# A two-layer attention and expert kernel: batches staggered through the second attention, routing arrays moved to PSUM, other counts of fill matmuls, and z of the first feed-forward stage made by ScalarE

## The chip, the cores and the metric

The kernel runs on one core of a Trainium2 chip. The metric is the device time of one execution in microseconds (us). Its engines are called PE (TensorE, matmuls), DVE (VectorE), ACT (ScalarE), POOL (GpSimd) and SP (SyncE, which here only starts DMAs). Three timed runs of the kernel before gave 264.97, 265.46 and 265.66 us, a median of 265.46 us.

## The reference

Two batches of 512 tokens with 128 features pass four residual blocks. Cut to what is computed:

```
x = x + xattn0(ctx, layernorm(x))      # 16 heads of 64, 77 context keys; q is scaled and shifted per head
x = x + experts0(layernorm(x))         # 8 experts, each takes its best 128 of 1024 tokens, gelu, width 512
x = x + xattn1(layernorm(x), ctx)      # one head of 128, 77 keys
x = x + experts1(layernorm(x))         # 32 experts of width 64, 4 per token, silu, plus a shared expert of 128

def _layernorm(x):  m = mean(x); v = var(x); return (x - m) / sqrt(v + 1e-5)

# experts1: how the four experts of a token are chosen
scores = sigmoid(tokens @ router_weight.T)
sfc = scores + router_bias
group_scores = top_k(sfc.reshape(T, 4, 8), 2)[0].sum(-1)     # best two of each group of 8
keep the 2 best groups; topk_idx = top_k(sfc where the group is kept else 0, 4)
topk_w = scores[topk_idx] / (sum + 1e-20) * 2.5
out = sum over the 4 of topk_w * down(silu(gate(x)) * up(x)) + shared(x)
```

## The kernel before

The 1024 tokens lie as eight tiles of 128 tokens on the 128 partitions (T = 8; TB = 4 tiles make a batch). The text of each engine is one straight queue, written by hand; engines meet only at semaphores. Nothing is reordered later, so a wait holds back everything that stands behind it on its engine. The stages follow each other in time:

- **Start** (to about 20 us): the context is normalized, keys and values are made, `M` (queries folded into keys) is built.
- **First attention** (about 20 to 80 us): `scores(i)`, `turn(i)` and `attend(i)` on PE for tile i, `submax(i)` and `sums(i)` on DVE, `exps(i)` on ACT, the normalization of the probabilities on POOL. From tile 2 on, the scores of a bank are three products (high and low parts) and a fourth product of only three contracted rows, `ones16[0:3]` times `crow`, which adds a constant (L849). PE takes scores(i) of banks 0 and 1, turn(i-2), scores(i) of bank 2, attend(i-2).
- **First experts**: z (`norm`, L1166, on DVE) is split into three bf16 parts for the gather; the logits are made from x itself and do not need z. A search of ten rounds (`SEARCH`) finds each expert's threshold (84 to 103 us), then come one-hot matrices S, the gather, eight experts, the scatter (to about 151 us).
- **Second attention** (about 150 to 173 us): both batches add the expert output to x (L1407), take statistics (L1158, L1161), POOL makes 1/sqrt(var + eps) (L434), DVE makes z (L1166), PE transposes it (`trans_half`, L775), ACT copies it (L615), PE makes scores on a bias row, DVE subtracts the maximum, ACT takes the exponential, PE transposes and multiplies with v, DVE adds the result to x (L1429), then statistics, z and transposes again. The loops run `for b in range(B)` step by step, both batches through each step.
- **Second experts** (from 173 us): 34 chunks (17 per batch, 128 hidden columns each). Step n of the loop does `gate_up(n)` (six matmuls of 512 columns), `spread(m)` (the routing weight spread over the hidden columns, one matmul) and `down_mm(m)` (three matmuls) for the chunks that the list `weigh` names. `LEAD = 6` steps pass before the first chunk is weighed, since the routing weights must be there; `CATCH_UP = 24` is the step from which every second step weighs two chunks. ACT makes silu (L729) and the high part of the weighed hidden chunk (L720), DVE multiplies silu by up (`mul_up`, L1504) and by the weight (`mul_w`, L1517), POOL makes the low part (L533), for the last five chunks DVE does (`low_last`, L1522).
- **Routing** of a batch in the second experts is a chain of small DVE instructions, `route_groups`, `route_mask`, `route_top`, `route_weights` (L1445 to L1496), all on arrays in SBUF. Those of batch 0 stand among the first `mul_up`, those of batch 1 in four blocks at steps 8, 10, 12 and 14.

`keep_clock(n, b)` issues n fill matmuls of 512 columns (L742), whose results nobody reads. `link(ins)` lets DVE wait for its own instruction.

Of the kernel before, what the change touches and what calls it, by code (L numbers as in the profile page):

```python
# [38 lines left out]
LEAD = 6  # L39
SECOND = 20  # L40
BY_DVE = 29
CATCH_UP = 24
CUT = 8

KEEP = {"start": 5, "context": 2, "softmax": 8, "search": 4, "ranks": 14, "norm2": 18, "zT": 4, "keys": 3, "norm3": 15}
NHU, NHW = LEAD + 2, 3
# [3 lines left out]
def block_kernel(nc, x, ctx, ctx_t, cols, f_pair, f_head, row, w_kv, wq_t, w_out, w1, w2, b2, l1w, gate, up, down,  # L50
                 out):
    es = ExitStack()
    with es:
# [24 lines left out]
        rwc = sb("rwc", [P, E0])  # L78

# [44 lines left out]
        crow = sb("crow", [3, H, B, J], BF16)  # L124
# [43 lines left out]
        sf = sb("sf", [P, TB, E1])  # L168
# [7 lines left out]
        r2 = sb("r2", [P, TB, E1])  # L176
# [96 lines left out]
        crow_ready = sem("crow_ready")  # L273
        zT_done = sem("zT_done")
# [16 lines left out]
        x1_ready = sem("x1_ready")  # L291
        l1k_done = sem("l1k_done")
# [4 lines left out]
        l1m_ready = sem("l1m_ready")  # L297
        mean_done = sem("mean_done")
# [4 lines left out]
        pr_ready = sem("pr_ready")  # L303
        zp_hi = sem("zp_hi")
# [33 lines left out]
        zlo_ready = sem("zlo_ready")  # L338
        x2_ready = sem("x2_ready")
# [28 lines left out]
        def _(sp):  # L368
# [9 lines left out]
            for part in range(3):  # L378
                sp.dma_start(crow[part:part + 1, :, :, :], crp[:, part, :, :]).then_inc(crow_ready, 16)
            sp.dma_start(cT[:], ctx_t).then_inc(ld["ctx_t"], 16)  # L380
# [19 lines left out]
        def _(pool):  # L400
# [123 lines left out]
            for b in range(B):  # L524
                pool.wait_ge(zhi_ready, b + 1)
                r = slice(512 * b, 512 * b + 512)
                g.tensor_tensor(z_lo[:, r], zT[:, r], z_hi[:, r].bitcast(F32), ALU.subtract).then_inc(zlo_ready, 1)
# [10 lines left out]
        def _(act):  # L538
# [102 lines left out]
            act.wait_ge(z_ready, 2 * T - 1)  # L641
# [3 lines left out]
            act.wait_ge(z_ready, 2 * T)  # L645
            a.activation(zp[:, 0, T - 1, :], z[:, T - 1, :], ACT.Copy).then_inc(zp_hi, 1)
            load_table(ACT.Gelu_apprx_tanh)

# [32 lines left out]

            for b in range(B):
                zcopy(b, 2)
            for b in range(B):
                act.wait_ge(p1s_ready, b + 1)
                a.activation(p1[:, b], p1[:, b], ACT.Exp).then_inc(p1_ready, 1)
                act.wait_ge(p1T_done, b + 1)
                a.activation(p1T[:, b], bank(3 + 3 * b, 0, TB * P, J), ACT.Copy).then_inc(p1T_ready, 1)
# [3 lines left out]
            def z_hi_copy(b):  # L692
                a.activation(z_hi[:, 512 * b:512 * b + 512], bank(b), ACT.Copy).then_inc(zhi_ready, 1)
# [41 lines left out]
        def _(pe):  # L735
# [47 lines left out]
            for k in range(3):  # L783
                pe.wait_ge(kT_ready, k + 1)
                for h2 in range(2):
                    r = slice(DH * h2, DH * h2 + DH)
                    for c in range(3 * k, min(3 * k + 3, PAIRS)):
# [341 lines left out]
            for n in range(len(weigh)):  # L1129
                if n == SECOND:  # L1130
                    weights(1)
                if n < B * CHS:
                    gate_up(n)
# [475 lines left out]
```

## Time and profile before

| | |
|---|---|
| timed runs, median (lowest to highest) | 265.46 us (264.97 to 265.66) |
| profiled execution, device time | 265.29 us |
| its span, first to last instruction | 263.6 us |
| busy: PE, DVE, ACT, POOL | 90%, 73%, 44%, 41% of the span |
| instructions | 4556 |

The span is 1.69 us shorter than the execution's own time; what lies around it is start and end. A matmul's recorded end is modelled and overlaps the next one, so the distance between starts is what a matmul costs. Some matmul records are missing. A busy PE may be busy with fill matmuls. The profile gives each wait the engine and line that released it.

### The profile page before, as it was taken

To read this page: it belongs to the slowest core of one execution; us is meant where nothing else is said; L and a number is where in the kernel's file an instruction comes from. 1 tells how busy PE (TensorE), PEld (TensorE's weight loads), DVE (VectorE), ACT (ScalarE), POOL (GpSimd) and SP (SyncE) were. 2 spreads that over 40 slices of the span, in tenths; PEclk is the share of its full clock that TensorE was granted. 3 is DMA by queue.
4 is the path that set the end of the run, shared out by engine and by line. 5 is a ranking of instruction groups with operands and counts; after the bars stand their busy time and mean duration, and the time that the engine had idled before them with its cause. 6 is when DMAs were issued, how large, how long until landed. Compare 5 with 4: busy or idle time off the path is not lost. (4 is left out here: it accounts for less than half of the span.)

```text
span 263.6 us, 4556 instructions
## 1 busy us (share of the span) xinstructions
PE 237.0 (90%) x1643; PEld 172.5 (65%) x1646; DVE 192.1 (73%) x572; ACT 114.8 (44%) x210; POOL 107.9 (41%) x119
## 2 busy tenths in 40 slices
PE   4899998999999667999899998896999889999984
PEld 1685676777787223567899856374776567777763
DVE  1798899988876887970544676879699975475674
ACT  2048562664446610254633305272554345545550
POOL 6152776877861002039400030430355354575720
PEclk9999999999999999999999999999999999999999
DMA  6708080000007800000000000000000000001001
GB/s 205 221 19 281 0 338 2 0 2 1 1 2 256 382 2 0 2 0 2 1 2 2 0 0 2 1 0 0 0 4 0 1 0 2 0 0 40 2 0 40
DMA packets 5342, 11.98 MB, mean 45 GB/s; under 512 B 559, under 2 KB 4169, under 8 KB 4681
## 3 DMA queue, kind: packets, MB, share of 16 engines
q1 hardware_dynamic: 5029, 10.65, 11.5%
q10 hardware_dynamic: 292, 1.05, 1.2%
q8 instruction: 13, 0.21, 0.3%
q14 instruction: 8, 0.07, 0.1%
HBM read 11.16 MB, written 0.52 MB: 44 GB/s over the span
## 5 line engine op out<-in xcount | busy, mean ns | idle before, releaser
L533 POOL TENSOR_TENSOR hw_lo<-region,hw_hi 128x512 fp32r<-128x512 f32 x29 | 37.2, 1296 | 40.4 <-ACT hw_hi L720 40.4
L729 ACT ACTIVATE region<-ps 128x512 f32<-128x512 f32 x34 | 20.4, 600 | 35.1 <-PE ps L1081 28.5
L1517 DVE TENSOR_TENSOR region<-region,ps 128x512 f32<-128x512 f32 x32 | 21.5, 686 | 17.7 <-PE ps L1105 9.8
L742 PE MATMUL ps<-ones 128*128 128x512 bf16 x109 | 28.0, 395 | 3.2 <-POOL ones L421 3.2
L1504 DVE TENSOR_TENSOR region<-region,ps 128x512 f32<-128x512 f32 x34 | 23.0, 681 | 1.4 <-PE ps L1081 1.3
L720 ACT ACTIVATE hw_hi<-region 128x512 fp32r<-128x512 f32 x34 | 20.8, 625 | 6.7 <-DVE region L1517 5.5
L879 PE MATMUL ps<-U,region 128*128 128x128 f32 x160 | 19.9, 279 | 0.2 <-ACT region L606 0.2
L485 POOL TENSOR_TENSOR region<-region,rc 128x1024 f32<-128x1024 f32 x8 | 15.3, 1918 | 11.2 <-DVE rc L1267 11.2
L879 PEld LDWEIGHTS ps<-U,region 128*128 128x128 f32 x160 | 18.5, 192 | 1.3 <-issue 0.4
L1116 PE MATMUL ps<-hw_hi,dn_lo 128*128 128x512 f32 x34 | 18.3, 537 | 0.0
L742 PEld LDWEIGHTS ps<-ones 128*128 128x128 bf16 x109 | 10.0, 100 | 12.4 <-POOL ones L421 3.2
L433 POOL TENSOR_SCALAR veps<-mv 128x4 f32<-128x4 f32 (+2 forms) x7 | 1.6, 233 | 40.1 <-DVE mv L1161 36.2
L1079 PE MATMUL ps<-z_hi,up_hi 128*128 128x512 f32 x34 | 13.9, 409 | 4.4 <-DVE region L1504 4.4
L659 ACT ACTIVATE region<-ps 128x1024 bf16<-128x1024 bf16 x8 | 8.3, 1034 | 18.8 <-PE ps L954 18.8
L606 ACT ACTIVATE region<-ps 128x512 f32<-128x512 f32 x16 | 8.7, 596 | 16.9 <-PE ps L866 16.9
L1255 DVE TENSOR_REDUCE mx<-ps 128x12 f32<-128x924 f32 (+1 forms) x16 | 12.5, 779 | 2.9 <-PE ps L849 2.9
L1119 PE MATMUL ps<-hw_lo,dn_hi 128*128 128x512 f32 x34 | 13.6, 399 | 0.9 <-DVE hw_lo L1522 0.9
L673 ACT ACTIVATE wk<-ps,cl 128x128 f32<-128x128 f32 x32 | 9.3, 384 | 11.6 <-PE ps L982 11.6
L1079 PE MATMUL ps<-z_hi,gate_hi 128*128 128x512 f32 x34 | 14.1, 413 | 0.0
L1117 PE MATMUL ps<-hw_hi,dn_hi 128*128 128x512 f32 x34 | 13.4, 394 | 0.0
L1001 PE MATMUL ps<-yp,region 128*128 128x128 bf16 x192 | 12.0, 219 | 1.4 <-DVE yp L1404 1.4
L1081 PE MATMUL ps<-z_hi,up_lo 128*128 128x512 f32 x34 | 13.3, 390 | 0.0
(263 smaller groups left out, 582.0 us busy)
## 6 DMA issues: line engine op xcount, KB each, us to landing
w1s<-in_w_dram SPq DMA_DIRECT2D x1, 2048.0 KB, 8.3
w2s<-in_w_dram SPq DMA_DIRECT2D x1, 2048.0 KB, 12.8
dn<-in_down_dram SPq DMA_DIRECT2D x1, 1088.0 KB, 7.0
gs<-in_gate_dram SPq DMA_DIRECT2D x1, 1088.0 KB, 5.0
us<-in_up_dram SPq DMA_DIRECT2D x1, 1088.0 KB, 7.5
wk<-in_w_kv_dram ACTq DMA_DIRECT2D x1, 512.0 KB, 4.7
wqT<-in_wq_t_dram SPq DMA_DIRECT2D x1, 512.0 KB, 7.1
xs<-in_x_dram ACTq DMA_DIRECT2D x1, 512.0 KB, 7.3
```

The lines of the kernel that those rows point to most:

```text
L485: g.tensor_tensor(pn[:, s, 0:H * JM].rearrange("p (h j) -> p h j", h=H), pe_[:, s, :, 0:JM], rc1[:, s].unsqueeze(2).broadcast_to([P, H, JM ...
L533: g.tensor_tensor(hw_lo[:, n % 3, :], hidden(n), hw_hi[:, n % 3, :].bitcast(F32), ALU.subtract)\
L720: a.activation(hw_hi[:, n % 3, :], hidden(n), ACT.Copy).then_inc(hwhi_ready, 1)
L729: a.activation(sg[:, n % 2, :], bank(n % 2), ACT.Silu).then_inc(sg_ready, 1)
L742: mm(bank(b), ones16[:], ones16[:].unsqueeze(1).broadcast_to([P, 4, P]), start=True, stop=True)
L879: ins = mm(bank(6 + s, 0, P), pT[:, s, c, :], U[:, b, c, :], start=(c == 0), stop=(c == NC - 1))
L1079: mm(to, hi[:, w], z_hi[:, r], start=True, stop=False)
L1116: mm(bank(6), dn_lo[:, w], hw_hi[:, k, :], start=(c == 0), stop=False)
L1117: mm(bank(6), dn_hi[:, w], hw_hi[:, k, :], start=False, stop=False)
L1119: mm(bank(6), dn_hi[:, w], hw_lo[:, k, :], start=False, stop=(c == CH)).then_inc(dn_done, 1)
L1504: v.tensor_tensor(hu[:, n % NHU, :], sg[:, n % 2, :], bank(2 + n % 2), ALU.mult).then_inc(hu_ready, 1)
L1517: v.tensor_tensor(hw[:, m % NHW, :], hu[:, n % NHU, :], bank(4 + m % 2), ALU.mult).then_inc(hw_ready, 1)
```

## The change

**Second attention.** The two batches go through it staggered instead of in step. The transposes read x itself (`turn_x2`) and no longer z; the mean is taken out by a centred weight (`l1qc`, made in the first attention), and the factor 1/sqrt(var + eps) is applied by DVE to the scores (`scores_of`), which also adds the bias row. ACT subtracts the maximum inside the exponential and sums it (`accum_out`). The z of batch 0 is made before the last statistics of batch 1. `z_hi` of a half is copied before `zT`, and DVE instead of POOL makes the low part of batch 0; chunk 0 starts with its high parts (`first_high`), its low part follows (`first_low`).

**Second experts.** `LEAD` is 9, `CATCH_UP` 20, the ring of `mul_up` outputs is 12 long; `hw` and `yT` have SBUF of their own. Routing is cut in ten pieces: five for batch 0 stand before the first `mul_up`, five behind the first five, those of batch 1 one per step from step 9. Most routing arrays lie in PSUM bank 7.

**First attention.** The three-row products stand ahead of the others of their banks (L849 before), on other partition rows for banks 1 and 2 (two more DMAs on SP, ahead of four loads); the `digits` constants are made at tile 0 instead of tile 2; four DVE instructions for `l1qc` and `bq_b` come at tile 4. In the start, the two row halves of the M products alternate.

**First experts.** DVE no longer makes z; ACT does, pair by pair, in the search.

**Fill.** 113 fill matmuls for 109; those of the second attention and behind it number 48 for 44.

On DVE, in the second attention, from the exponentials' sums on (`p` are probabilities, `xs` is x, `st` and `mv` statistics). Before:

```order
L1424 TENSOR_REDUCE sm<-p 128x4
L1425 RECIPROCAL sm<-sm 128x4
L1429 SCALAR_TENSOR_TENSOR xs<-ps,sm,xs 128x128 x4
L1158 BN_STATS st<-xs 128x6 x4
L1161 BN_AGGR mv<-st 128x2 x4
L1424 TENSOR_REDUCE sm<-p 128x4
L1425 RECIPROCAL sm<-sm 128x4
L1429 SCALAR_TENSOR_TENSOR xs<-ps,sm,xs 128x128 x4
L1158 BN_STATS st<-xs 128x6 x4
L1161 BN_AGGR mv<-st 128x2 x4
L1166 TENSOR_SCALAR z<-xs,mv,rstd 128x128 x8
L1445 TENSOR_TENSOR sf<-sc,rw 128x128
```

The same place on DVE now:

```order
L1492 RECIPROCAL sm<-sm 128x4
L1496 SCALAR_TENSOR_TENSOR xs<-ps,sm,xs 128x128 x4
L1225 BN_STATS st<-xs 128x6 x4
L1228 BN_AGGR mv<-st 128x2 x4
L1492 RECIPROCAL sm<-sm 128x4
L1496 SCALAR_TENSOR_TENSOR xs<-ps,sm,xs 128x128 x4
L1233 TENSOR_SCALAR z<-xs,mv,rstd 128x128 x4
L1225 BN_STATS st<-xs 128x6 x4
L1228 BN_AGGR mv<-st 128x2 x4
L1518 TENSOR_TENSOR z_lo<-zT,z_hi 128x512
L1233 TENSOR_SCALAR z<-xs,mv,rstd 128x128 x4
L1539 TENSOR_TENSOR ps<-sc,rw 128x128
```

The sums (L1424) are gone, the first half of z has moved ahead of the second statistics, and the subtraction for `z_lo` is new.

On PE, between the last fill of the second attention and chunk 2 (`lw` is the router, `z_hi`, `z_lo` the parts of z, `ones` fill). Before, the first chunk's products stand behind both transposes and both router products:

```order
L742 MATMUL ps<-ones 128x512 x15
L775 MATMUL ps<-ident,z 128x128 x4
L742 MATMUL ps<-ones 128x512 x4
L775 MATMUL ps<-ident,z 128x128 x4
L1063 MATMUL ps<-lw,zT 128x32 x8
L1079 MATMUL ps<-z_hi,gate_hi 128x512
L1080 MATMUL ps<-z_lo,gate_hi 128x512
```

Now:

```order
L798 MATMUL ps<-ident,z 128x128 x4
L765 MATMUL ps<-ones 128x512 x3
L1140 MATMUL ps<-z_hi,gate_hi 128x512
L1141 MATMUL ps<-z_hi,gate_lo 128x512
L1140 MATMUL ps<-z_hi,up_hi 128x512
L1141 MATMUL ps<-z_hi,up_lo 128x512
L1090 MATMUL ps<-lw,zT 128x32 x4
L1144 MATMUL ps<-z_lo,gate_hi 128x512
L1144 MATMUL ps<-z_lo,up_hi 128x512
L765 MATMUL ps<-ones 128x512 x3
L798 MATMUL ps<-ident,z 128x128 x4
```

Chunk 0 and the router of batch 0 stand between the two transposes; behind the rows shown follow chunk 1, the router of batch 1 and eight fill matmuls.

On DVE, in the first attention, after the scores of tile 0 (`mx` maxima, `region` the shifted scores). Before:

```order
L1259 TENSOR_TENSOR region<-ps,mx 128x308
L1294 TENSOR_TENSOR rwc<-ps,lw 128x8
L1266 TENSOR_REDUCE sm<-region 128x16
L1267 RECIPROCAL rc<-sm 128x16
L1255 TENSOR_REDUCE mx<-ps 128x12
```

Now:

```order
L1326 TENSOR_TENSOR region<-ps,mx 128x308
L1362 TENSOR_SCALAR digits<-digit_i 128x7 x10
L1365 MEMSET best 128x128
L1367 TENSOR_TENSOR rwc<-ps,lw 128x8
L1333 TENSOR_REDUCE sm<-region 128x16
```

The ten shifts and the memset stand ahead of the sum of tile 0; before, they stood behind the scores of tile 2.

The core of the diff:

```diff
-LEAD = 6
+LEAD = 9
-CATCH_UP = 24
+CATCH_UP = 20
-KEEP = {... "norm2": 18, "zT": 4, "keys": 3, "norm3": 15}
-NHU, NHW = LEAD + 2, 3
+KEEP = {... "x2": 2, "raw": 3, "exp1": 8, "exp2": 6, "keys": 3, "norm3": 9, "zhi": 3,
+        "norm4": 3, "silu": 8}
+NHU, NHW = LEAD + 3, 3
 # SP
+            sp.wait_ge(crow_ready, 16 * 3)
+            for k in (1, 2):
+                sp.dma_start(crow[32 * k:32 * k + 3, h0:h0 + HB[k], :, :], crow[0:3, h0:h0 + HB[k], :, :])
 # ACT, first experts
-            a.activation(zp[:, 0, 0:T - 1, :], z[:, 0:T - 1, :], ACT.Copy)
+            for q in range(4):
+                for t in range(2 * q, 2 * q + 2):
+                    a.activation(z[:, t, :], xs[:, t, :], ACT.Identity, bias=nmr[:, t:t + 1], scale=rstd[:, t:t + 1])
+                a.activation(zp[:, 0, 2 * q:2 * q + 2, :], z[:, 2 * q:2 * q + 2, :], ACT.Copy).then_inc(zp_hi, 1)
 # ACT, second attention
-                a.activation(p1[:, b], p1[:, b], ACT.Exp).then_inc(p1_ready, 1)
+                for t in range(TB):
+                    ins = a.activation(p1[:, b, t, :], p1[:, b, t, :], ACT.Exp, bias=sm4[:, b, 0, t:t + 1],
+                                       accum_out=sm4[:, b, 1, t:t + 1])
 # PE, scores(i)
+                if i >= 2:
+                    pe.wait_ge(sub_done, 2 * i - 1 if 0 in banks else 2 * i)
+                    for k in banks:
+                        constants(k, True)
 # DVE, second attention
+            add_moe(0)
+            stats_of(0, x2_ready, 1)
+            add_moe(1)
+            scores_of(0)
+            stats_of(1, x2_ready, 2)
+            scores_of(1)
+            attended(0)
+            stats_of(0, x3_ready, 1)
+            attended(1)
+            norm_of(0)
+            stats_of(1, x3_ready, 2)
...
+            norm_of(1)
 # DVE, routing
-                link(v.tensor_tensor(gg[:, 0], gg[:, 0], gg[:, 1], ALU.add))
+                link(v.tensor_tensor(gg[:, 0], ggp[:, 0], gg[:, 1], ALU.add))
-            ROUTE = [route_groups, route_mask, route_top, route_weights]
+            ROUTE = [route_bias, route_sums, route_better, route_mask, route_top, route_ties, route_chosen, route_total,
+                     route_weights, route_parts]
+            for piece in ROUTE[:5]:
+                piece(0)
+            for n in range(len(weigh)):
...
+                if n < 5:
+                    ROUTE[5 + n](0)
+                if LEAD <= n < LEAD + len(ROUTE):
+                    ROUTE[n - LEAD](1)
```

## Rows read from the trace of the kernel before

**Rows 1.** The page, granted clock in 40 slices of the span, tenths.

```profile
PEclk9999999999999999999999999999999999999999
```

**Rows 2.** Windows: stretch, length, busy us (count) of PE, PEld, DVE, ACT, POOL, clock, DMA.

```profile
38.50:74.00 35.50, 34.36 (x229) 26.77 (x229) 31.58 (x59) 16.91 (x29) 27.38 (x20) 1.00 0.02 8
```

**Rows 3.** Waits, PE, 184.84 to 255 us: waiting line, releaser, us in all, times, longest.

```profile
PE ps L1079 <- DVE region L1504: 2.0, 3, 1.1
```

**Rows 4.** Timeline, scores of tile 3, bank 0: start, us, instruction, count, idle before.

```profile
38.85 0.37 PE L847 MATMUL ps<-M_lo,zq_hi 128*128 128x462 f32 x1
39.06 0.38 PE L848 MATMUL ps<-M_hi,zq_lo 128*128 128x462 f32 x1
39.37 0.37 PE L849 MATMUL ps<-crow,ones 3*128 3x462 bf16 x1
```

**Rows 5.** Timeline of the first attention, tiles 0 to 4.

```profile
27.22 1.44 DVE L1266 TENSOR_REDUCE sm<-region 128x16 f32<-128x1232 f32 x1 [1.20 <-ACT region L597]
27.68 1.27 POOL L460 TENSOR_TENSOR zq_lo<-zT,zq_hi 128x512 fp32r<-128x512 f32 x1
...
29.95 1.12 DVE L1259 TENSOR_TENSOR region<-ps,mx 128x924 f32<-128x924 f32 x1
...
32.15 0.48 PE L846 MATMUL ps<-M_hi,zq_hi 128*128 128x462 f32 x1
...
37.76 4.09 DVE L1298 TENSOR_SCALAR digits<-digit_i 128x7 int32<-128x7 int32 x10
...
46.14 0.45 PE L846 MATMUL ps<-M_hi,zq_hi 128*128 128x462 f32 x1 [0.96 <-DVE region L1259]
```

**Rows 6.** Timeline and list of DMAs: the load of `lw` and its first reader.

```profile
18.38 0.57 SPq L381 DMA_DIRECT2D lw<-in_l1w_dram  x1
...
25.54 0.29 PE L885 MATMUL ps<-lw,minus_mean 128*128 128x8 f32 x2
...
lw<-in_l1w_dram SPq DMA_DIRECT2D x1, 212.0 KB, 2.9
```

**Rows 7.** Timeline of the second attention.

```profile
151.11 0.87 DVE L1158 BATCH_NORM_STATS2 st<-xs 128x6 f32<-128x128 f32 x4
...
152.80 1.04 POOL L434 TENSOR_TENSOR rstd<-veps,neghalf 128x4 f32<-128x4 f32 x1
...
156.24 0.60 ACT L615 ACTIVATE zT<-ps 128x512 f32<-128x512 f32 x1 [9.10 <-PE ps L775]
...
162.65 1.13 DVE L1429 SCALAR_TENSOR_TENSOR xs<-ps,sm,xs 128x128 f32<-128x128 f32 x4 [0.78 <-PE ps L1050]
...
168.07 1.08 DVE L1166 TENSOR_SCALAR z<-xs,mv,rstd 128x128 f32<-128x128 f32 x4
...
172.62 0.29 DVE L1445 TENSOR_TENSOR sf<-sc,rw 128x128 f32<-128x128 f32 x1 [1.87 <-ACT sc L697]
```

**Rows 8.** Timeline, start of the second experts.

```profile
174.29 0.19 PEld L1079 LDWEIGHTS ps<-z_hi,gate_hi 128*128 128x128 f32 x1
...
174.85 1.14 ACT L729 ACTIVATE region<-ps 128x512 f32<-128x512 f32 x2
...
175.65 0.19 PEld L1079 LDWEIGHTS ps<-z_hi,gate_hi 128*128 128x128 f32 x1
...
184.84 0.19 PEld L1079 LDWEIGHTS ps<-z_hi,gate_hi 128*128 128x128 f32 x1
```

**Rows 9.** Timeline, one routing instruction in batch 0 and in batch 1.

```profile
175.18 0.23 DVE L1460 TENSOR_TENSOR gg<-gg 128x64 f32<-128x64 f32 x1
...
197.18 1.30 POOL L533 TENSOR_TENSOR hw_lo<-region,hw_hi 128x512 fp32r<-128x512 f32 x1 [0.49 <-ACT hw_hi L720]
...
197.20 1.36 DVE L1460 TENSOR_TENSOR gg<-gg 128x64 f32<-128x64 f32 x1
```

**Rows 10.** Timeline, DVE on 128 columns, one input from PSUM.

```profile
129.13 0.28 DVE L1397 TENSOR_TENSOR y<-ps,b2s 128x128 f32<-128x128 f32 x1
```

**Rows 11.** Timeline, the first five fill matmuls of the program.

```profile
3.24 2.31 PE L742 MATMUL ps<-ones 128*128 128x512 bf16 x5 [3.24 <-POOL ones L421]
```

More of the change, by code:

```diff
@@ L38 @@
 CHS = CH + 1
-LEAD = 6
+LEAD = 9
 SECOND = 20
 BY_DVE = 29
-CATCH_UP = 24
+CATCH_UP = 20
 CUT = 8
-KEEP = {"start": 5, "context": 2, "softmax": 8, "search": 4, "ranks": 14, "norm2": 18, "zT": 4, "keys": 3, "norm3": 15}
-NHU, NHW = LEAD + 2, 3
+KEEP = {"start": 5, "context": 2, "softmax": 8, "search": 4, "ranks": 14, "x2": 2, "raw": 3, "exp1": 8, "exp2": 6, "keys": 3, "norm3": 9, "zhi": 3,
+        "norm4": 3, "silu": 8}
+NHU, NHW = LEAD + 3, 3
 EPS = 1e-5
@@ L523, in _ @@
                     ln(TB * b, TB * b + TB, 5 + 2 * k + b).then_inc(ln_rstd, 1)
[L524 to L527, printed above, removed]
+            pool.wait_ge(zhi_ready, 2)
+            g.tensor_tensor(z_lo[:, 512:], zT[:, 512:], z_hi[:, 512:].bitcast(F32), ALU.subtract).then_inc(zlo_late, 1)
             for n in range(BY_DVE):
@@ L722, in _ @@
             for n in range(len(weigh)):
+                if n == 3:
+                    z_hi_copy(1)
                 if n in (LEAD, SECOND):
@@ L784, in _ @@
                 pe.wait_ge(kT_ready, k + 1)
-                for h2 in range(2):
-                    r = slice(DH * h2, DH * h2 + DH)
-                    for c in range(3 * k, min(3 * k + 3, PAIRS)):
+                last = min(3 * k + 3, PAIRS) - 1
+                for c in range(3 * k, last + 1):
+                    for h2 in range(2):
+                        r = slice(DH * h2, DH * h2 + DH)
                         ins = mm(bank(3 + k if h2 == 0 else [6, 0, 1][k], BJ * (c - 3 * k), BJ), wqT[r, c, :],
                                  kT[r, c].rearrange("p b j -> p (b j)"), start=True, stop=True)
-                    ins.then_inc(m_done, 1)
+                        if c == last:
+                            ins.then_inc(m_done, 1)
             pe.wait_ge(ld["wv"], 16)
@@ L835, in scores, with constants @@
                     pe.wait_ge(zqlo_ready, b + 1)
+                def constants(k, first):
+                    nh, h0, at = HB[k], sum(HB[:k]), 32 * k if first else 0
+                    r = slice(at, at + 3)
+                    return mm(bank(k, 0, nh * J).rearrange("p (h j) -> p h j", h=nh), ones16[r, :],
+                              crow[r, h0:h0 + nh, b, :], start=first, stop=not first)
+                if i == 2:
+                    pe.wait_ge(crow_moved, 16 * 2)
+                if i >= 2:
+                    pe.wait_ge(sub_done, 2 * i - 1 if 0 in banks else 2 * i)
+                    for k in banks:
+                        constants(k, True)
                 for k in banks:
                     nh, h0 = HB[k], sum(HB[:k])
-                    if i > 0 and k != 1:
+                    if i == 1 and k != 1:
                         pe.wait_ge(sub_done, 2 * i - 1 if k == 0 else 2 * i)
@@ L1064, in _ @@
                 ins.then_inc(rl_done, 1)
-            pe.wait_ge(gate_split, 2)
-            pe.wait_ge(esel_ready, 3)
+            turn_x2(0)
+            keep_clock(KEEP["raw"], 6)
+            raw_scores(0)
+            turn_x2(1)
+            raw_scores(1)
+            keep_clock(KEEP["exp1"], 6)
+            turn_probs(0)
+            keep_clock(KEEP["keys"], 6)
+            attend_1(0)
+            keep_clock(KEEP["exp2"], 6)
+            turn_probs(1)
+            keep_clock(KEEP["keys"], 6)
+            attend_1(1)
+            keep_clock(KEEP["norm3"], 6)
+            trans_half(0, 6, T + 4)
             def weights(b):
@@ L1094, in gate_up, with first_high, first_low @@
                 by_parts(bank(2 + n % 2), up_hi, up_lo, c, b).then_inc(u1_done, 1)
+            def first_high(to, hi, lo):
+                w, r = slice(0, P), slice(0, 512)
+                mm(to, hi[:, w], z_hi[:, r], start=True, stop=False)
+                mm(to, lo[:, w], z_hi[:, r], start=False, stop=False)
+            def first_low(to, hi):
+                return mm(to, hi[:, 0:P], z_lo[:, 0:512], start=False, stop=True)
             def spread(n):
@@ L1404, in _, with add_moe @@
                 v.tensor_tensor(yp[:, s, 2], y3[:], yp[:, s, 1], ALU.subtract).then_inc(yp_ready, 1)
-            for b in range(B):
+            def add_moe(b):
                 dve.wait_ge(sc_done, 2 * (E0 - 1) + b + 1)
```

275 lines of the change are left out of this document (151 added, 124 removed).

## The prediction

> **What bounds the kernel now.** I read the clock row first, then the windows, then PE's waits, then the timelines of the places that change. The granted clock reads 9 in every slice, the top of its scale [rows 1], so nothing is to be won there, only lost. From 38.5 to 74 us PE is busy for 34.36 of 35.50 us [rows 2]: the first attention is bound by PE's own queue, save for a wait of 0.96 us at 46.14 [rows 5]. The second attention (150.4 to 173 us) is a chain over DVE, POOL, ACT and PE in which each waits for the last; fill matmuls keep PE busy in it. In the second experts PE has real work again. It takes up chunk 2 at 175.65 and chunk 6 only at 184.84 [rows 8], 9.2 us for four chunks that at 1.36 us each (174.29 to 175.65) are 5.4 us of work, plus about 0.4 us of weight transposes. Behind that it waits another 2.0 us for `mul_up`, three times, while the routing of batch 1 runs on DVE [rows 3].
>
> **First attention, the three-row products: 0.2 us per tile less.** Two products in a row start 0.21 us apart (38.85 to 39.06), but the three-row product behind them starts 0.31 us after the last [rows 4]. I count 0.10 us for each change between the two kinds. Before, scores(i) of banks 0 and 1 change four times; with both three-row products first, twice: 0.2 us per tile, six tiles, 1.2 us. Bank 2 has its one product either way. The bounds: nothing, if the change costs at the new places what it costs now, and 0.4 us per tile, 2.4 us, if the second of two such products hides in the first, as they lie on different rows. The Trainium skill, TensorEngine Tiling (Array Packing), Key Properties, says that switching the tiling mode drains TensorE and that different tiles work in parallel. By it the upper bound would be the value. No row here shows two such products side by side, so I stay with 1.2 us.
>
> **First attention, the moved constants: 1.7 us lost at tile 2, 1.2 us won at tile 4.** The ten shifts of seven numbers take 4.09 us [rows 5] because POOL subtracts beside them. At tile 0 they meet the same pair of POOL subtractions, the last of them from 27.68 to 28.95. So DVE comes to the sum of tile 0 at about 29.9 instead of 27.22, 2.7 us late. The first difference of tile 1 (29.95 plus 1.12, so 31.07) ends at 33.8, and PE, which before took up the scores of tile 2 at 32.15 [rows 5], starts at 33.85: 1.7 us late. What was late stays late until tile 4. There the shifts no longer stand before DVE's sum of tile 2, and the wait at 46.14 with its run-up, 1.16 us, is not needed. With the 0.2 us won at each of tiles 2 and 3 PE takes up the scores of tile 4 at 46.2, 0.1 us late. Tiles 4 to 7 then win 0.2 us each. The four new DVE instructions at tile 4 (under 1 us, and up to 1.9 us behind a POOL copy) are hidden, for DVE has over 1 us per tile to spare. Sum for this stage: 1.2 - 1.7 + 1.16, 0.7 us won; bounds -0.7 and +1.9 us.
>
> **Edits at nothing.** The M products of the start alternate row halves, but DVE, not PE, is late there. SP sends two more DMAs ahead of `lw`, 18.38 plus about 3.2 us, plus 2.9 us to land: 24.5 us, before its reader at 25.54 [rows 6]; each us beyond that margin of 1.0 us is lost whole. z by ACT (eight copies and four splits, about 4.4 us) lies in the search, where ACT is mostly idle; what it makes for DVE still comes some 2 us before DVE asks, and that margin is the cover. The centred weight, the wider `c1` and `bq_b` stand beside the search.
>
> **Second attention.** I walk from 150.4 us, with the lengths of [rows 7]: statistics 1.3 us for a batch with their second half, 1/sqrt 1.04 us plus 0.3 us, an ACT copy 0.60 us, the addition to x 1.13 us, z 1.08 us; a semaphore 0.1 us. Scores of batch 0 are raw at 153.9, scaled at 155.4 (four instructions of about 0.23 us and a reduction of 0.48 us). ACT's four exponentials with sums: no row shows one with `accum_out`; between 0.25 and 0.5 us each, I take 0.3, so 156.7. The eight fill matmuls behind the raw scores of batch 1 last until 157.7, so they end last, by 1 us: turned at 158.2, attended at 160.1, x of batch 0 ready at 161.3, statistics 162.6, 1/sqrt 164.0. Batch 1's x is ready at 164.8, and z of batch 0 is made 164.8 to 165.9. It was 168.07 before [rows 7]: 3.2 us earlier. What is late next: the statistics of batch 1 stand behind it, POOL's 1/sqrt ends at 168.6 and holds DVE's `z_lo` until then, so z of batch 1 ends at 170.4 (before 170.75), only 0.35 us earlier. The routing of batch 0 starts then, 170.5 instead of 172.62 [rows 7], and its first five pieces (4.1 us by the same instructions before) end at 174.6.
>
> PE makes chunks 0 and 1 between the transposes, done at 173.4; ACT's table load for silu stands behind the sigmoid of batch 1 as before, so the first silu is at 174.85 to 175.45, where it was [rows 8], and the eight fill matmuls end before it. From there DVE alternates `mul_up` (0.65 us) and a routing piece (0.95, 0.97, 1.05, 0.6, 0.85 us): chunk 5 is multiplied at 183.8. PE's up products of chunk n wait for `mul_up` of n-2; this carries PE through chunk 7 by 184.6. At 184.6 it takes up chunk 8, where before it took up chunk 6 at 184.84 with the weight transposes done. Two chunks (2.72 us) less 0.4 us of transposes plus 0.24 us: **2.6 us won**.
>
> **Routing arrays in PSUM: 2.0 us won.** One addition of 64 columns takes 0.23 us in batch 0 and 1.36 us in batch 1, where it starts 0.02 us after POOL's subtraction of 1.30 us and ends just behind it [rows 9]. The instructions so held add up to some 3.5 us, and blocks of up to 3.5 us between two `mul_up` make PE wait 2.0 us in three places [rows 3]; with the refilling some 3 us from 184.84 to the last chunk. Now each step has one piece of at most 1.05 us, with at most one input from SBUF beside POOL: 1.2 us of `mul_w` and `mul_up` and the piece stay under PE's ten matmuls of a step (2.3 us). Only steps 9 and 10, with seven matmuls, leave some 0.8 us. I take 2.0 of 3 us; bounds 0.5 and 3 us. By the Trainium skill, VectorE: DVE Perf Modes, section on the TRN2 errata, an instruction from PSUM pays 120 cycles where one from SBUF pays 58, about 65 ns more: an estimate of 1 us on the routing of batch 0, and 261.3 us in all. The trace disagrees: 128 columns take 0.28 us with an input from PSUM [rows 10] and 0.29 us from SBUF (172.62 in [rows 7]). What no row shows is a DVE instruction that writes PSUM; between nothing and 0.1 us each, I take nothing.
>
> **Tail: 0.2 us lost.** `weigh` puts 20 matmuls instead of 16 behind the last chunk's up product, so that product ends 0.9 us earlier and the rest is 1.1 us longer, held by DVE's low parts.
>
> **Sum.** 0.7 + 2.6 + 2.0 - 0.2 is 5.1 us: 265.29 becomes 260.2 us for a profiled execution (span 258.5). The median of the runs is 0.17 us above that execution; I predict **260.3 us**.
>
> **Rivals.** A: the gains don't add up. The first attention gives nothing or loses (constants pay as before, `lw` late), ACT's exponentials take 0.5 us, and DVE's pieces hold PE at steps 9 to 18: -0.7 + 2.1 + 0.7 - 0.2, 1.9 us, 263.5 us. For it: DVE is then late everywhere by less than 1 us. Against: all its pieces are short. B: more than forecast, three-row products in parallel (2.4 for 1.2 us) and no wait left in the second experts (3 for 2 us): 258.1 us. For it: they lie on different rows; against: no row shows it. C, slower: the clock falls. From 173.4 us on PE has gaps behind every `mul_up`, and the fill is cut from 18 and 15 in a row to 8 and 9. At the lower level five fill matmuls take 2.31 us, 0.42 us apart [rows 11], at the upper 0.227 [rows 8]: 0.19 us for each matmul. 27 of them eat the whole gain, that is the point from which it decides; 16 us at the lower level hold 38, 7.2 us: 267.5 us. Against: PE's gaps at 176 to 184 us were longer before and the clock stayed [rows 1].
>
> **How the numbers follow.** Forecast (258.9 to 261.8) 0.60; A (261.8 to 264.7) 0.22; B (below 258.9) 0.10; C 0.05, slower; within 0.8 us of before 0.03. A measurement here tells 0.3% (0.8 us) from no change. Faster 0.92, same 0.03, slower 0.05. The range, 258.0 to 263.4 us, leaves out half of B, the far part of A, and C.
>
> **What would show it.** Right: z of batch 0 made 3 us earlier, chunk 8 taken up near 184 us of the old time, routing instructions of batch 1 all under 0.5 us, no PE wait over 0.5 us behind step 10, starts of the scores 6.2 us apart, a stall near tile 2. Wrong: a wait for `lw` on PE, scores 6.4 us apart, fill matmuls on the path for over 1 us, DVE instructions on PSUM longer than 0.35 us for 128 columns, or a clock row below 9.

## The result, and the profile after

The changed kernel takes 257.79 us (median of four runs, 257.63 to 258.06); the kernel before took 265.53 us beside it. The ratio is 0.9707, with a 95% interval from 0.9686 to 0.9728, so 7.7 us faster. I had forecast 260.3 us with a range down to 258.0. The direction was right, the size was not: the time lies 0.2 us below the range and 0.3 us below the 258.1 us of rival B. The profiled execution took 257.84 us, its span is 256.1 us (before 263.6).

Stages by the starts of the same instructions in both traces:

| place | before, us | after, us | gained so far |
|---|---|---|---|
| first scores on PE (L844) | 19.96 | 20.49 | -0.5 |
| scores of tile 2 | 32.15 | 34.35 | -2.2 |
| expert output added to x, batch 0 | 150.39 | 149.00 | 1.4 |
| z of batch 0 in the second attention | 168.07 | 163.37 | 4.7 |
| first silu | 174.85 | 173.03 | 1.8 |
| chunk 6 taken up by PE | 184.84 | 180.03 | 4.8 |
| last up product begins its last third | 254.11 | 245.48 | 8.6 |
| end | 263.6 | 256.1 | 7.5 |

The first line is no part of the change. Four kernels whose code is the same up to there (the changed one, e1, e2 and e3 below) started their first three-row product at 21.43, 20.86, 20.51 and 21.49 us. Up to 0.4 us of this is the first load: DVE takes up the context at 5.26 us in the changed kernel and at 4.88 in e2. Most of the rest arises in the sixteen products with `wk` that follow at about 9 us. They take 4.43 us in the changed kernel and in e3, 3.63 and 3.69 us in e1 and e2, and the profile gives a granted clock of 1.00 for all four. Why they differ stays open. The alternated row halves of the M products are not the cause: the 0.5 us is there before them, and DVE copies M in 1.75 us (1.76 before).

From the last transposes of the first attention (75.91 us before, 74.50 after) to the addition of the expert output the gain stays at 1.4 us: the first experts, with z made by ACT, neither won nor lost anything.

The page of the changed kernel, granted clock in 40 slices, has the same row of nines as [rows 1]. Its timeline of PE at the scores of tile 2, and the same product at tiles 6 and 7 (start, us, instruction, count, idle before):

```profile
34.35 0.38 PE L865 MATMUL ps<-crow,ones 3*128 3x462 bf16 x2 [1.61 <-DVE region L1326]
34.66 0.48 PE L884 MATMUL ps<-M_hi,zq_hi 128*128 128x462 f32 x1
...
58.12 0.37 PE L865 MATMUL ps<-crow,ones 3*128 3x462 bf16 x2
...
64.05 0.37 PE L865 MATMUL ps<-crow,ones 3*128 3x462 bf16 x2
...
74.50 1.09 PE L904 MATMUL ps<-ident,region 128*128 128x128 f32 x8 [0.68 <-POOL region L501]
```

Two three-row products together take 0.37 us, as long as one alone took [rows 4]. From 58.12 to 64.05 is 5.93 us for a tile; before, the same distance was 6.4 us (three-row products at 53.37 and 59.78 us). The wait of 1.61 us is the stall at tile 2 that was forecast as 1.7. The last row is new: with shorter tiles PE waits for POOL's normalization ahead of the last transposes.

Windows of the changed kernel in the second experts (stretch, length, busy us of PE, PEld, DVE, ACT, POOL, clock, DMA):

```profile
171.00:183.45 12.45, 12.41 (x53) 8.37 (x53) 10.17 (x31) 6.80 (x12) 1.29 (x1) 1.00 0.00 1
183.45:204.00 20.55, 20.55 (x93) 15.27 (x92) 17.70 (x59) 10.85 (x19) 9.51 (x8) 1.00 0.00 1
204.00:212.00 8.00, 8.00 (x39) 5.96 (x38) 6.07 (x14) 3.94 (x7) 4.71 (x4) 1.00 0.01 2
```

The profile lists no wait of PE in these stretches, where it had waited three times for `mul_up` [rows 3]. Recorded ends overlap, so the starts say more. While DVE routes batch 1, chunks of ten matmuls are taken up 2.30 us apart, from 189.98 to 206.08 us, without an exception. In the routing of batch 0 something is still lost: from chunk 2 (173.65 us) to chunk 6 (180.03 us) are 6.4 us for 5.5 us of work, where it had been 9.2 us. The instruction that was stretched to 1.36 us [rows 9] starts here 0.16 us into a subtraction of POOL, and keeps its 0.23 us:

```profile
192.08 1.30 POOL L544 TENSOR_TENSOR hw_lo<-hw,hw_hi 128x512 fp32r<-128x512 f32 x1 [0.95 <-ACT hw_hi L741]
...
192.24 0.23 DVE L1554 TENSOR_TENSOR gg<-ps,earlier 128x64 f32<-128x64 f32 x1
```

### The profile page after: what moved, and what is told of

The parts are those of the page before. It is cut to its first block, busy times and chain, and to the rows that moved or that the text cites. A ratio compares the mean times of both kernels' runs of the same rounds, so it can differ in the third digit from the quotient of the medians.

```text
span 256.1 us, 4581 instructions
## 1 busy us (share of the span) xinstructions
PE 233.5 (91%) x1643; PEld 173.5 (68%) x1646; DVE 184.2 (72%) x566; ACT 119.6 (47%) x235; POOL 106.4 (42%) x118
## 4 chain that ended last, share of the span: by engine, by line
PE 75%; DVE 16%; POOL 2%; issue 2%; DMA 2%; ACT 1%; DVEq 0%; POOLq 0%
PE ps L1122 6%; PE ps L917 6%; PE ps L1124 6%; PE ps L1123 6%; PE ps L765 5%; PE ps L1040 4%; PE ps L1000 4%; PE ps L1170 3%; PE ps L904 3%; PE ps L1155 3%; PE ps L1167 3%; PE ps L1168 3%; PE ps L1031 3%; DVE cmp L1408 2%; PE ps L884 2%
## 5 line engine op out<-in xcount | busy, mean ns | idle before, releaser
L544 POOL TENSOR_TENSOR hw_lo<-hw,hw_hi 128x512 fp32r<-128x512 f32 x28 | 35.8, 1295 | 30.6 <-ACT hw_hi L741 30.6
L1627 DVE TENSOR_TENSOR hw<-region,ps 128x512 f32<-128x512 f32 x32 | 21.4, 686 | 16.6 <-PE ps L1155 13.6
L765 PE MATMUL ps<-ones 128*128 128x512 bf16 x113 | 29.7, 394 | 3.2 <-POOL ones L434 3.2
L1614 DVE TENSOR_TENSOR region<-region,ps 128x512 f32<-128x512 f32 x34 | 23.1, 682 | 3.6 <-PE ps L1124 2.3
L741 ACT ACTIVATE hw_hi<-hw 128x512 fp32r<-128x512 f32 x32 | 19.2, 624 | 1.8 <-DVE hw L1627 1.8
L917 PE MATMUL ps<-U,region 128*128 128x128 f32 x160 | 19.2, 275 | 0.2 <-ACT region L617 0.2
L1122 PE MATMUL ps<-z_hi,up_hi 128*128 128x512 f32 x33 | 13.3, 404 | 0.0
L1326 DVE TENSOR_TENSOR region<-ps,mx 128x924 f32<-128x924 f32 (+1 forms) x16 | 12.8, 800 | 0.5
## 6 DMA issues: line engine op xcount, KB each, us to landing
w2s<-in_w_dram SPq DMA_DIRECT2D x1, 2048.0 KB, 12.9
```

Of the source, the lines that this page charges most:

```text
L544: g.tensor_tensor(hw_lo[:, n % 3, :], hidden(n), hw_hi[:, n % 3, :].bitcast(F32), ALU.subtract)\
L741: a.activation(hw_hi[:, n % 3, :], hidden(n), ACT.Copy).then_inc(hwhi_ready, 1)
L765: mm(bank(b), ones16[:], ones16[:].unsqueeze(1).broadcast_to([P, 4, P]), start=True, stop=True)
L917: ins = mm(bank(6 + s, 0, P), pT[:, s, c, :], U[:, b, c, :], start=(c == 0), stop=(c == NC - 1))
L1122: mm(to, hi[:, w], z_hi[:, r], start=True, stop=False)
L1614: v.tensor_tensor(hu[:, n % NHU, :], sg[:, n % 2, :], bank(2 + n % 2), ALU.mult).then_inc(hu_ready, 1)
```

## The experiments

All medians are of timed runs; the kernel before was run beside each group: 265.85 us (e1 to e4), 265.87 (e5 to e8), 265.53 (e9 to e12), 265.55 (e13, e14). From e5 on most kernels start from e4, the best so far. Each run also has a mean granted clock. In 11 of the 36 runs of the kernel before in these groups it is 0.991 or 0.992, and those took 266.4 to 267.2 us, about 1 us more than the others; where in the kernel it fell is not known. So where a kernel's runs fall in two groups by this clock, a median hides it, and the groups are given below.

### The first attention: e1 to e4

**e1_rows_together**: the products ahead of banks 0, 1 and 2 all on rows 0 to 2.

```diff
-nh, h0, at = HB[k], sum(HB[:k]), 32 * k if first else 0
+nh, h0, at = HB[k], sum(HB[:k]), 0
```

> The changed kernel, but the two three-row products that stand ahead of banks 0 and 1 read the same partition rows 0 to 2 (bank 2 too). Theory 1 (the two run side by side because they lie on different rows): they start 0.2 us apart again, each of tiles 2 to 7 is 0.2 to 0.28 us longer (starts of the scores 6.15 to 6.2 us apart instead of 5.94), 1.2 to 1.7 us in all: 259.0 to 259.5 us. Theory 2 (only the fewer changes between the two kinds of product pay): nothing changes, 257.8 us.

**e2_three_row_last**: each three-row product last in its bank again.

```diff
-                    for k in banks:
-                        constants(k, True)
...
-                    if i < 2:
-                        ins = constants(k, False)
+                    ins = constants(k, False)
```

> The changed kernel, but each three-row product stands behind the three others of its bank again, on rows 0 to 2, as in the kernel before. Theory 1 (0.48 us per tile came from this order): starts of the scores 6.4 us apart, 2.5 to 2.9 us slower, 260.3 to 260.7 us. Theory 2 (the shorter tiles have another cause, such as the moved constants on DVE): the distance stays under 6.2 us and the time under 259.3 us.

e1: 258.72 us (ratio 0.9723, 0.9694 to 0.9752). e2: 260.95 us (0.9795, 0.9764 to 0.9826). PE in e1, tiles 4 and 5:

```profile
47.57 0.57 PE L865 MATMUL ps<-crow,ones 3*128 3x462 bf16 x2
48.07 0.48 PE L884 MATMUL ps<-M_hi,zq_hi 128*128 128x462 f32 x1
...
53.72 0.57 PE L865 MATMUL ps<-crow,ones 3*128 3x462 bf16 x2
```

On the same rows the two take 0.57 us instead of 0.37: they follow each other. A tile is 6.14 us. In e2 a tile is 6.40 us (47.75 to 54.16). So of the 0.46 us per tile, 0.20 come from the two running side by side and 0.26 from two changes fewer between the kinds of product, 0.13 each, where I had read 0.10. By the distances theory 1 holds in both. The times fit less well. The median of e1 is only 0.9 us above the changed kernel, 0.3 us below theory 1's range, where the lengths of the tiles give 1.2. The median of e2 is 3.2 us above it, 0.25 us over theory 1's range, and three of its four runs have a mean clock of 0.993; the fourth, at 1.0, took 259.92 us. The trace of e1 (its only run of four at a low mean clock, 0.992) and that of e2 show the granted clock at 0.50 for 3.4 us behind the same wait of 1.61 us that the changed kernel has at tile 2.

**e3_digits_tile2** and **e4_digits_at_start**: the ten shifts and the memset back at tile 2, or made while DVE waits for the first load.

```diff
 # e4, POOL and DVE, at the start
+            g.iota(digit_i[:], [[1, NM]], base=1, channel_multiplier=0).then_inc(digit_ready, 1)
...
+            dve.wait_ge(digit_ready, 1)
+            for k in range(SEARCH):
+                ins = v.tensor_scalar(digits[:, k, :], digit_i[:], 3 * (SEARCH - 1 - k), None, ...)
```

> The changed kernel with the ten shifts and the memset of DVE back at tile 2. Theory 1 (my step: at tile 0 they cost 1.6 us of stall, at tile 2 they cost a wait at tile 4): PE takes up the scores of tile 2 about 1.6 us earlier, a wait of 1 to 1.5 us comes back at tile 4 or 5 because PE now goes through a tile in 5.94 us and DVE has less slack, so the end lies within 0.5 us of 257.8 us. Theory 2 (the place costs nothing at tile 2 since DVE has slack there): 256.2 us.

> The changed kernel with the ten shifts and the memset made in the first 5 us, where DVE waits for the context (POOL's iota stands ahead of its long memset). Theory 1 (the shifts at tile 0 are what holds the scores of tile 2 for 1.6 us, and nothing else is late there): 1.3 to 1.6 us faster than the changed kernel, 256.2 to 256.5 us, and no wait for DVE at tile 2 over 0.3 us. Theory 2 (POOL's low parts, which end at 29.4 us, or the start of the tiles hold it as well): less than half of that, 257.1 us or more.

e3: 259.5 us (0.9741, 0.9711 to 0.977), slower than both theories had it. e4: **255.9 us (0.9612, 0.959 to 0.9635)**, 1.9 us faster than the changed kernel, a little more than theory 1 had it. PE in e3:

```profile
32.72 0.38 PE L865 MATMUL ps<-crow,ones 3*128 3x462 bf16 x2
...
38.67 0.37 PE L865 MATMUL ps<-crow,ones 3*128 3x462 bf16 x2
...
46.72 0.37 PE L865 MATMUL ps<-crow,ones 3*128 3x462 bf16 x2 [2.04 <-DVE region L1326]
...
54.25 0.37 PE L865 MATMUL ps<-crow,ones 3*128 3x462 bf16 x2
```

and e3's windows behind that wait:

```profile
44.00:46.00 2.00, 0.68 (x7) 0.48 (x5) 1.93 (x4) 0.00 (x0) 1.47 (x1) 1.00 0.00 0
...
48.00:50.00 2.00, 2.00 (x9) 1.77 (x8) 1.97 (x3) 0.06 (x1) 1.04 (x2) 0.50 0.00 0
50.00:52.00 2.00, 2.00 (x11) 1.42 (x10) 1.82 (x2) 1.52 (x4) 2.00 (x2) 0.67 0.00 0
```

From its own start e3 reaches tile 2 1.7 us earlier than the changed kernel (11.2 against 12.9 us behind the first three-row product). At tile 4 DVE is then 2.1 us late, since PE goes through a tile faster than before, and 1.6 us more go in the next tile (7.53 us for 5.94), where the granted clock is at half, its lower level of 1.2 GHz. That fall is what no theory had. It does not explain the whole time: the two runs of e3 at a mean clock of 0.993 took 259.7 and 259.8 us, the two at 0.998 and 1.0 still 259.3 and 259.0, where 1.7 us won and 2.1 us lost would give 258.2. This stays open. In e4 every tile from 2 on is 5.94 us.

### The routing: e5 to e7

On top of e4. **e5_arrays_in_sbuf**: ten pieces, arrays in SBUF. **e6_four_blocks**: arrays in PSUM, the pieces of batch 1 in four blocks. **e7_sbuf_and_blocks**: both.

```diff
 # e5, e7
-            sf, r3p, r2p = held_in_psum(0), held_in_psum(P), held_in_psum(2 * P)
+            sf, r3p, r2p = sfs[:], r3s[:], r2s[:]
 # e6, e7
-                if LEAD <= n < LEAD + len(ROUTE):
-                    ROUTE[n - LEAD](1)
+                for piece in {LEAD + 2: ROUTE[0:2], LEAD + 4: ROUTE[2:4], LEAD + 6: ROUTE[4:7], LEAD + 8: ROUTE[7:10]}.get(n, []):
+                    piece(1)
```

> The kernel with the constants at the start (255.9 us), the routing still cut into ten pieces, but all its arrays in SBUF. Theory 1 (PSUM matters: an instruction with both inputs in SBUF waits out a POOL subtraction of 1.3 us): in batch 1 single routing instructions take 1.0 to 1.36 us again and PE waits at some steps from 9 on, 0.5 to 1.5 us slower, 256.4 to 257.4 us. Theory 2 (the fine cut alone does it): the held instructions stay under PE's step of 2.3 us, within 0.3 us of 255.9 us.

> The kernel with the constants at the start (255.9 us), arrays in PSUM, but the pieces of batch 1 in four blocks (2, 2, 3 and 3 pieces at steps 11, 13, 15 and 17) as before. Theory 1 (PSUM is what removed PE's waits): blocks of at most 2.5 us next to 1.2 us of products, PE waits under 0.5 us in all, 255.9 to 256.3 us. Theory 2 (the fine cut is what removed them): waits for the up product's buffer of 0.5 to 1 us at two or three steps, 256.9 to 257.9 us.

> The kernel with the constants at the start (255.9 us), routing arrays in SBUF and the pieces of batch 1 in four blocks, so as before the change. Theory 1 (my third term stands, and is 3 us and not 2): 2.5 to 3.5 us slower, 258.4 to 259.4 us, PE waiting three or four times for the up product's buffer. Theory 2 (the gain behind step 6 came from the longer ring and the other LEAD): under 1 us slower, below 256.9 us. If e5 and e6 each cost little and this one much, the two parts stand in for each other.

e5: **264.4 us** (0.9945, 0.9921 to 0.997). e6: **255.91 us** (0.9624, 0.9599 to 0.965). e7: 258.76 us (0.9732, 0.9703 to 0.9762). So PSUM is worth 2.9 us with four blocks, and the fine cut with PSUM nothing (e6 against e4). In SBUF the fine cut costs 5.6 us more than four blocks, far beyond both theories. DVE in e5, with the POOL subtraction that holds the first of these:

```profile
191.46 1.29 POOL L547 TENSOR_TENSOR hw_lo<-hw,hw_hi 128x512 fp32r<-128x512 f32 x1 [0.95 <-ACT hw_hi L744]
...
191.56 1.26 DVE L1557 TENSOR_TENSOR gg<-ggs,earlier 128x64 f32<-128x64 f32 x1
...
194.57 1.16 DVE L1564 SCALAR_TENSOR_TENSOR sfs<-gm,sfs 128x128 f32<-128x128 f32 x1
...
197.46 1.17 DVE L1573 TENSOR_TENSOR r<-sfs,top 128x128 f32<-128x128 f32 x1
...
200.26 1.27 DVE L1579 TENSOR_TENSOR_SCAN r3s<-scan_keep,r2s 128x128 f32<-128x128 f32 x1
...
203.09 1.34 DVE L1586 SCALAR_TENSOR_TENSOR r3s<-r,r2s 128x128 f32<-128x128 f32 x1
```

The starts are 2.8 to 3.0 us apart: each step now meets one POOL subtraction and so takes longer on DVE than PE's ten matmuls (2.3 us). DVE becomes the bound for these steps, and the weights of batch 1 come late, as the waits of PE in e5 show:

```profile
PE ps L1118 <- DVE wp L1609: 2.8, 1, 2.8
PE ps L1125 <- DVE region L1617: 2.3, 4, 0.9
```

The clock row of its page shows a fall behind them. All six runs of e5 have a mean clock of 0.990 to 0.993, so the fall is part of the 8.5 us that e5 lies above e4 and of the 5.6 us above e7; how much was not separated:

```profile
PEclk9999999999999999999999999999999988999999
```

### The second attention: e8 to e11

On top of e4. **e8_in_step**: z of batch 0 behind the last statistics of batch 1. **e10_in_step_filled**: the same with 15 fill matmuls ahead of the z transposes.

```diff
-            norm_of(0)
             stats_of(1, x3_ready, 2)
+            norm_of(0)
+            norm_of(1)
 # z_lo of batch 0
-            norm_of(1)
 # e10
-"norm3": 9
+"norm3": 15
```

> The kernel with the constants at the start (255.9 us), but z of batch 0 is made behind the last statistics of batch 1, as before the change, and DVE's low part of batch 0 behind both z. Theory 1 (the staggering carries the second term): chunk 0 starts 1 us later and the time rises by 0.7 to 1.2 us, 256.6 to 257.1 us. Theory 2 (the first silu hangs on batch 1: its z, transposes, router, sigmoid and the table load behind it): z of batch 1 comes 1 us earlier, while POOL's 1/sqrt runs beside z of batch 0; the time is 255.3 to 256.2 us.

> As e8_in_step, with 15 instead of 9 fill matmuls ahead of the first z transposes, so that PE does not wait 1.66 us there. Theory 1 (e8 lost 2.8 us because the clock fell for 7 us behind that wait, and the order of the two batches is worth little): the clock row reads 9 throughout and the time is 255.5 to 256.3 us. Theory 2 (the staggering itself is worth over 0.7 us): 256.6 us or more with a clock that does not fall.

e8: median 258.68 us (0.9725, 0.9665 to 0.9784), but no run took that. Two took 257.14 and 257.39 us at a mean clock of 0.999 and 1.0, two 259.97 and 260.04 us at 0.985. e10: 257.09 us (0.9668, 0.9631 to 0.9706), theory 2, and the same as the first two runs of e8. So the staggering is worth 1.2 us (theory 1 of e8, at the end of its range), with or without the six fill matmuls, and the fall of the clock another 2.7 us in the runs that have it. The trace of e8 is of such a run. Its PE:

```profile
163.67 0.66 PE L799 MATMUL ps<-ident,z 128*128 128x128 f32 x4 [1.66 <-DVE z L1234]
...
165.53 0.63 PE L1142 MATMUL ps<-z_hi,gate_lo 128*128 128x512 f32 x1
165.96 0.63 PE L1141 MATMUL ps<-z_hi,up_hi 128*128 128x512 f32 x1
```

and its windows:

```profile
164.00:168.00 4.00, 3.96 (x17) 2.97 (x15) 1.81 (x5) 1.08 (x2) 0.04 (x1) 0.64 0.01 2
168.00:172.00 4.00, 4.00 (x14) 2.64 (x15) 2.87 (x24) 0.50 (x2) 0.00 (x0) 0.51 0.00 0
```

PE waited 1.66 us, then its clock was at half for nearly 7 us, with the real products of chunk 0 in them, 0.43 us apart instead of 0.23. In e10 the wait is 0.37 us and the clock stays.

**e9_lead_6**: LEAD 6, CATCH_UP 24, the ring of `mul_up` outputs 9 long. **e11_no_fill_norm4**: `"norm4": 3` becomes 0.

> The kernel with the constants at the start (255.9 us) with LEAD 6 and CATCH_UP 24, the ring 9 long. The routing weights of batch 0 are there at 179.4 us in its trace, PE's step 5 ends at 178.2 us. Theory 1 (the later first weighing belongs to the gain of the second experts' start): PE waits 1.2 us for the weights at step 5, the tail is 0.2 us shorter; 256.7 to 257.3 us. Theory 2 (the lead is worth nothing once no piece holds PE): 255.6 to 256.2 us.

> The kernel with the constants at the start (255.9 us) without the three fill matmuls ahead of the transposes of the second z. z is ready at 166.46 us there and the transposes start at 167.13 us. Theory 1 (these fills are on the path to the first silu): silu and chunk 2 start 0.5 to 0.6 us earlier, 255.3 to 255.5 us. Theory 2 (the first mul_up hangs on DVE's routing, or the clock falls): no gain, 255.8 us or more.

e9: 257.05 us (0.9663, 0.9624 to 0.9701), theory 1: PE waits 1.2 us ahead of the transposes of the weights, and the clock holds. e11: 255.57 us (255.25 to 255.74; 0.9609, 0.9564 to 0.9654). In its trace the first silu comes 5.33 us behind the start of the second z instead of 5.89, and the span is 0.6 us shorter; the ratios of e11 and e4 do not tell the two apart.

### The parts in the kernel before, and the tail: e12 to e14

**e12_before_three_row_first**: the kernel before with the order and rows of the three-row products of the changed one. **e14_before_two_edits**: with the shifts at the start as in e4 as well. **e13_catch_up_16**: e11 with CATCH_UP 16.

> The kernel before with the one edit of the three-row products: from tile 2 on they stand first, on rows of their own. Theory 1 (PE takes 0.46 us less per tile, but DVE's wait at tile 4 grows from 0.96 to about 2 us, as in e3): 1.3 to 1.9 us faster than before, and up to 1 us less than that where the clock falls behind the longer wait. Theory 2 (the edit carries its whole 2.8 us by itself): 2.5 us or more faster, 263.0 us or less.

> The kernel before with the three-row products first on rows of their own and the ten shifts and the memset made in the first 5 us. Theory 1 (e12 gained nothing because DVE's wait at tile 4 grew and the clock fell behind it): no wait for DVE over 0.3 us, no fall of the clock, 2.8 us for the products and 1.2 us for the wait: 261.3 to 261.8 us. Theory 2 (a new limit, POOL or DVE, takes part of it): starts of the scores over 6.1 us apart, 262.5 us or more.

> As e11_no_fill_norm4 (255.6 us), with CATCH_UP 16: nine instead of seven steps weigh two chunks, so that fewer of them are left behind the last up product. Theory 1 (my fourth term: what stands behind the last up product waits for DVE's low parts): the tail is up to 0.9 us shorter while the last spread comes 0.9 us later, and the waits of 1 us there go; 254.8 to 255.4 us. Theory 2 (the work is the same and the chain from product to low part to down product then stands bare at the end): 255.6 us or more.

e12: 265.4 us (0.9968, 0.994 to 0.9996), almost nothing. Its ten runs fall in two groups: 263.35, 263.46 and 263.72 us with a mean clock of 0.997 and more, and seven from 265.22 to 265.89 with 0.990 to 0.994. PE in e12:

```profile
46.53 0.38 PE L846 MATMUL ps<-crow,ones 3*128 3x462 bf16 x2 [2.07 <-DVE region L1278]
```

and a window behind it:

```profile
48.00:50.00 2.00, 2.00 (x8) 1.68 (x8) 1.97 (x3) 0.00 (x0) 1.03 (x2) 0.50 0.00 0
```

The wait of 0.96 us has grown to 2.07, which takes 1.1 us of the 2.8 won, and the clock takes the rest in most runs. e14: 262.19 us (0.987, 0.9842 to 0.9898), 3.4 us faster; its tiles are 5.94 us apart and no wait for DVE is left. It lies 0.4 us above theory 1, and PE's new wait for POOL (0.47 us, as at 74.50 above) is of that size. e13: 256.59 us (0.9658, 0.9625 to 0.9691), 1.0 us slower than e11, theory 2. PE waits in e13 behind 220 us:

```profile
PE ps L1168 <- DVE yT L1640: 1.1, 1, 1.1
PE ps L1171 <- DVE hw_lo L1635: 0.9, 1, 0.9
```

The first is for the copy of batch 0's sum, which must be out of its bank before the next batch's first down product.

## Why the prediction was off, point by point

The sum had 5.1 us, the two profiled spans differ by 7.5. Stage by stage the first attention gave 0.7 us more than forecast, the second attention with the start of the experts 0.6, the routing arrays 1.1, and the tail nothing more. The step that failed first is the price of the three-row products; the second is the discount on the arrays in PSUM.

- **Three-row products, 1.2 us forecast.** This is the first mis-sized term. The upper bound, 2.4 us, was right in kind: two products on different rows do run side by side (e1). By the lengths of the tiles (0.46 to 0.48 us each, six tiles) the edit is worth 2.8 us: 0.26 us per tile for two changes where I had counted 0.20, and 0.20 us for running side by side where I had put nothing. The rule of the Trainium skill, TensorEngine Tiling (Array Packing), Key Properties, that different tiles work in parallel would have given this bound; e1 agrees with it, 0.37 us for two on different rows and 0.57 us on the same. I had weighed it down since no row showed such a pair.
- **Moved constants, 1.7 us lost and 1.16 won.** The loss is right to 0.1 us (e3 reaches tile 2 1.7 us earlier). The gain is right in the sum from before to after, where the old wait with its run-up is what goes. Unseen was how the two edits lean on each other: with the faster tiles alone the wait grows to 2.1 us, which takes 1.1 us of the 2.8, and in seven of ten runs of e12 the fall of the clock behind it takes the rest. A better step would have been to ask how long DVE's late sum holds a PE that has become faster. The stage won 1.9 us from its own start (1.4 plus the 0.5 lost in the start), forecast 0.7. The tiles' 2.8 us less 1.7 and with 1.16 more make 2.3. The trace has 2.5 us just ahead of PE's wait for POOL at 74.50 (the transposes before it start at 71.89 before and 69.91 after, and the 0.5 us of the start), and 1.9 behind it; that wait I had not seen coming. The lower bound of this stage was added up wrongly: with nothing for the products it is -1.7 + 1.16, so -0.5 and not -0.7, and rival A's time is 0.2 us too high.
- **Second attention and start of the experts, 2.6 us forecast.** Right in its chain: z of batch 0 at 163.37 us, to which I had come (164.8 less the 1.4 us already won). Exponentials with sums start 0.34 us apart (0.3 taken). Wrong where I put a loss: POOL's 1/sqrt did not hold DVE's `z_lo`, so routing began at 168.22 instead of 169.1. Chunk 8 was taken up at 182.77 us, 184.2 on the old clock, where 184.6 was forecast. Two chunks (2.72 us) and 0.7 us less 0.2 us for the weight transposes behind it make 3.2 us. e10 puts 1.2 us of it on the staggering, e9 1.2 us on the later first weighing (with the longer ring). The other 0.8 us no run isolates. The first silu hangs on batch 1, not on z of batch 0: of the 4.7 us won there 1.8 are left at the silu.
- **Arrays in PSUM, 2.0 us forecast.** The second mis-sized term: 2.9 us by e7 and 3.1 us by subtraction (7.5 less 1.4 and 3.2, plus 0.2). The upper bound of 3 us was the right value, since no wait was left. I had also given the fine cut a part in it; e6 shows that it has none. That I took nothing extra for an instruction on PSUM was right: 128 columns take 0.29 us with input and output in bank 7 (180.34 us), and 0.30 us in the first that writes there (168.22 us). The price that the Trainium skill states in VectorE: DVE Perf Modes, section on the TRN2 errata, shows in none of them.
- **Tail, 0.2 us lost.** Right: the last up product ends 0.9 us earlier by its place and the rest is 1.1 us longer. Moving more chunks ahead makes it worse (e13).
- **Edits at nothing.** Right. `lw` was issued at 22.01 us and landed 2.8 us later, 1.2 us ahead of its reader at 26.06; PE did not wait for it.
- **Signs.** The distance of the scores is 5.94 us and not 6.2. A PE wait over 0.5 us behind step 10 came once, 0.6 us for DVE's low part (L1632) near the end.
- **Rivals.** B came true on both of its points. It got 0.10 because I had each of its two bounds as unlikely on its own, and the range stopped half way into it; in both terms the discount from the upper bound rested on no row. That B's 258.1 us lies so near the measured time is partly luck: of the 1.6 us more from the three-row products only 0.7 were left behind the stage, and the second attention gave 0.6 us that B did not have. C named the right risk at the wrong size: the clock did fall, in other kernels, behind a single wait of PE of 1.6 to 2.1 us. Its price per matmul holds, though [rows 11] could not show it as a matter of the granted clock, which the profile gives as 1.00 there; e8's products at 0.50 are 0.43 us apart. The changed kernel has a wait of 1.61 us at tile 2 and kept a mean clock of 0.998 or more in all four runs, while e1 lost it behind the same wait in one run of four and e2 in three. What tells them apart stays open.

## What to carry to other kernels

Two products of a few rows, each on rows of its own, ran in the time of one here, and they were cheapest next to each other (e1, e2). Before an edit that makes one engine faster, look for the wait that will grow with it, and move independent work into the first idle microseconds: that alone gave 1.9 us more (e4). While POOL streams from SBUF, put DVE's small arrays in PSUM before thinking of how to cut the work; the finer cut in SBUF only met POOL more often (e5). And look at the single runs before you read a median: e8 and e12 each have two groups, 2.7 and 2 us apart.

## What the runs showed of the hardware

- Two three-row products on different rows: 0.37 us for both; on the same rows 0.57 us; a change between three-row and 128-row products costs 0.13 us (0.26 us per tile for two, e2 against e1).
- Behind one wait of PE of 1.6 to 2.1 us the granted clock fell to its lower level, 1.2 GHz (0.50 in the windows), in the traces of e1, e2, e3, e8 and e12, for 3.4 us in the first attention and nearly 7 us in e8. It did so in some runs only: 7 of 10 in e12, 2 of 4 in e8. A tile of the first attention was 1.6 us longer with it (7.53 us in e3 and e12), the two groups of runs are 2 us apart in e12 and 2.7 us in e8.
- A DVE instruction that writes PSUM costs what one that writes SBUF does (0.29 to 0.30 us for 128 columns). One with an input in PSUM kept its 0.23 us beside a POOL subtraction (192.24 us); the same one with both inputs in SBUF took 1.26 us (e5, 191.56 us).
- ACT's exponential of 77 columns with `accum_out` takes 0.34 us and a second instruction of 0.19 us for the sum, with starts 0.34 us apart (changed kernel, 154.39 and 154.73 us).
- The first scores start up to 1 us apart in traces of kernels with the same code up to there: up to 0.4 us by the load of the context, most of the rest by sixteen products that take 3.6 to 4.4 us.
